# Table lookups in three wide groups over four PSUM banks, and the pair products of the last two tiles on TensorE in two steps

**Trace summary.** One profiled execution on the slowest core, in us unless ns is written; L12 is line 12 of the kernel. 1 busy time (PEld: TensorE's weight loads), 2 busy tenths in 40 slices (PEclk: granted clock), 3 DMA queues, 4 the chain that ended last, 5 costly groups with the idle time before them and its releaser, 6 DMA issues.

```text
span 267.1 us, 4501 instructions
## 1 busy us (share of the span) xinstructions
PE 122.3 (46%) x1936; PEld 108.1 (40%) x1936; DVE 113.8 (43%) x254; ACT 37.6 (14%) x87; POOL 95.2 (36%) x106
## 2 busy tenths in 40 slices
PE   0052200010139344211685733221599797796896
PEld 0052000010139231110675522100499697696895
DVE  4982000020289950000299930000345799159901
ACT  3910000000000000000460000000221601224102
POOL 4877777775000057776000047777000000002000
PEclk9998555555575955555595955555589989999599
DMA  6699400000000001000002100000004030003000
GB/s 220 209 400 392 146 7 6 7 7 6 0 4 0 2 4 7 9 7 7 0 2 59 52 4 6 7 6 6 4 2 102 10 77 1 2 2 71 9 0 0
DMA packets 7709, 12.44 MB, mean 47 GB/s; under 512 B 2655, under 2 KB 5715, under 8 KB 7562
## 3 DMA queue, kind: packets, MB, share of 16 engines
q1 hardware_dynamic: 3403, 8.68, 9.6%
q0 software_dynamic: 3168, 0.98, 3.9%
q10 hardware_dynamic: 1119, 2.50, 3.0%
HBM read 9.73 MB, written 0.03 MB: 37 GB/s over the span
## 4 chain that ended last, share of the span: by engine, by line
PE 30%; issue 23%; DVE 21%; another core or an unknown queue 18%; DMA 3%; ACT 2%; SPq 2%; ACTq 1%; DVEq 0%
PE ps_h L601 10%; PE ps_gram L575 10%; DVE onehot L403 9%; DVE pairs L414 4%; PE ps_gram L601 4%; PE ps_h L617 3%; PE ps_look L554 2%; DMA tbl<-in_small_tbl 2%; DVE tbl L386 2%; DVE gram L467 1%; SPq L191 1%; DMA z<-gram 1%; DVE tbl L391 1%; DVE emb_t L446 1%
## 5 line engine op out<-in xcount | busy, mean ns | idle before, releaser
L258 POOL DMA_INDIRECT emb_b<-in_tbl,ids x96 | 93.0, 969 | 92.2 <-DVE emb_t L446 61.6
L554 PE MATMUL ps_look<-tbl,onehot 128*128 128x96 bf16 x472 | 35.5, 249 | 75.9 <-DVE onehot L403 40.9
L554 PEld LDWEIGHTS ps_look<-tbl,onehot 128*128 128x128 bf16 x472 | 31.4, 123 | 79.7 <-issue 49.1
L575 PE MATMUL ps_gram<-emb_t 16*50 16x50 f32 (+1 forms) x1024 | 28.7, 234 | 60.5 <-issue 50.2
L403 DVE TENSOR_SCALAR onehot<-id_all,iota_f 128x512 bf16<-128x512 f16 (+1 forms) x108 | 32.0, 363 | 47.1 <-PE ps_look L554 33.5
L575 PEld LDWEIGHTS ps_gram<-emb_t 16*50 16x50 f32 (+1 forms) x1024 | 20.5, 129 | 68.7 <-issue 66.0
L302 ACT ACTIVATE gram<-ps_gram 50x400 f32<-50x400 f32 (+1 forms) x40 | 19.1, 479 | 184.3 <-PE ps_gram L575 181.5
L467 DVE COPY gram<-ps_gram 42x336 f32<-42x336 f32 (+1 forms) x24 | 12.6, 527 | 52.6 <-PE ps_gram L575 47.9
L601 PE MATMUL ps_h<-z,w 128*128 128x128 f32 (+2 forms) x264 | 34.8, 296 | 0.6 <-ACT z L316 0.6
L601 PEld LDWEIGHTS ps_h<-z,w 128*128 128x128 f32 (+2 forms) x264 | 33.5, 210 | 1.2 <-issue 0.9
L414 DVE TENSOR_REDUCE pairs<-ps_look 128x128 f32<-128x384 f32 (+1 forms) x24 | 14.0, 588 | 36.2 <-remote 35.0
(11 more groups left out here) (34 smaller groups left out, 42.8 us busy)
## 6 DMA issues: line engine op xcount, KB each, us to landing
id_all<-id_scratch SPq DMA_DIRECT2D x4, 832.0 KB, 4.5
w<-in_w_slots SPq DMA_DIRECT2D x1, 2816.0 KB
emb_b<-in_tbl,ids POOLq DMA_INDIRECT x96
tbl<-in_small_tbl ACTq DMA_DIRECT2D x2, 400.0 KB, 5.0
z<-gram SPq DMA_DIRECT2D x7, 112.0 KB
tbl<-in_small_tbl ACTq DMA_DIRECT2D x3, 256.0 KB, 5.9
w<-in_W_top SPq DMA_DIRECT2D x1, 512.0 KB
z<-gram SPq DMA_DIRECT2D x4, 98.0 KB
```

Of the source, the lines that this page charges most:

```text
L258: pool.indirect_dma_start(out=emb_b[:, t % 2, k, 0:DIM], out_offset=None, in_=a[f"tbl_{BIG[k]}"], in_offset=bass.IndirectOffsetOnAxis(ap=i ...
L554: last = pe.matmul(ps_look[n % 2][:, 2 * PARTS * k:2 * PARTS * (k + 1)], lhsT=onehot[:, c % OH_RING, k, :], rhs=tbl3[:, at:at + 2, :, :].r ...
L575: last = pe.matmul(ps_gram[q][64 * half:64 * half + fields, n * fields:(n + 1) * fields], lhsT=e, rhs=e, start=True, stop=True)
```

**Old kernel.**

| what | value |
|---|---|
| median of 3 runs | 269.76 us |
| the profiled execution | 268.92 us, span 267.1 us |
| mean granted TensorE clock in it | 0.706 of full |
| busy in the span: TensorE, VectorE, ScalarE, GpSimd | 122.3, 113.8, 37.6, 95.2 us |
| one indirect DMA on GpSimd, mean | 969 ns; 96 of them, about 1.25 us from start to start |
| first and last gather of the first two tiles start at | 3.40 and 64.27 us |
| of the third tile | 95.83 and 124.72 us |
| of the fourth tile | 156.69 and 185.45 us |
| one comparison on VectorE, mean, 128x640 and 128x512 | 378 and 354 ns |

**Computes.**

```python
e = jnp.stack([tbl_f[ids[:, f]] for f in range(50)], axis=1)   # 512 x 50 x 16; 26 tables have 1000 or 1250 rows, 24 have 12500 or 125000
gram = jnp.einsum('bid,bjd->bij', e, e)                        # 50 x 50 per sample
z = gram[:, i_idx, j_idx]                                      # the 1225 pairs i < j
h = jnp.concatenate([z, dense_ctx], axis=1)                    # 512 x 1241
h = jnp.maximum(h @ W_top1 + b_top1, 0.0)                      # 1241 x 512
h = jnp.maximum(h @ W_top2 + b_top2, 0.0)                      # 512 x 256
y = h @ W_top3                                                 # 256 x 1
```

**Patch.** The small fields are looked up in three groups instead of six (10, 4 and 12 fields), so one comparison makes the one-hots of up to 12 fields; the ring has six entries of 12 instead of eight of 5. The partial sums go through four PSUM banks, two of which are those of the layers (of the pair products for the last tile). The order on VectorE is new: the next tile's first comparisons come ahead of a tile's last sum, and the first tile's big fields are transposed within the second tile's lookup. On TensorE a quarter of the first tile's first layer comes ahead of the second tile's pair products.

The pair products of tiles 2 and 3 are made in two passes over the samples: one with the first 38 fields, and one with 50 x 12 (tile 2) or 44 x 6 (tile 3). VectorE keeps only the products of the last six fields of tile 3. The layout of `z` (eleven slots still) and its moves are new, and GpSimd issues none of the moves any more. The core of the diff:

```diff
@@ constants
-GROUPS = [(0, 5), (5, 10), (10, 14), (14, 18), (18, 22), (22, 26)]
-GROUP = 5
+GROUPS = [(0, 10), (10, 14), (14, 26)]
+GROUP = 12
+BANKS = [(0, 5), (5, 10), (10, 14), (14, 18), (18, 22), (22, 26)]
+GROUP_BANKS = [(0, 2), (2, 3), (3, 6)]
...
-LATE = 8
-EARLY = FIELDS - LATE
-EARLY_BIG = EARLY - NS
-DOTS_FROM = 2
-CHUNKS = [(0, 8), (8, 14), (14, 16)]
+EARLY = NS + 12
+MID = EARLY + 6
+CHUNKS = [[(0, 6), (6, 10), (10, 12), (12, 20), (20, 24)]] * 3 + [[(0, 6), (6, 10), (10, 12), (12, 18)]]
+EARLY_CHUNKS = 3
+DOTS = FIELDS - MID
+HALF = QUAD // HALVES
+FIT = 512 // EARLY
+OVER = HALF - FIT
...
+SP_MOVES = [3, 4, 4, 5]
+OH_RING = 6
...
+        OUTS_ACT = [(8, 8), (4, 4), (6, 4), (6, 8)]
+        OUTS_DVE = [(0, 0), (4, 4), (6, 4), (6, 0)]
...
+        def look_bank(t, b):
+            n = (len(BANKS) * t + b) % 4
+            if n < 2:
+                return ps_look[n][:, :]
+            if t == LAST:
+                return ps_gram[n - 2][:, :]
+            return ps_h1[:, :, :].rearrange("p c n -> p (c n)") if n == 2 else ps_h2[:, :]
...
@@ sync
+            def late_move(t, k):
+                rows = LATE_AT + k if t < LAST else LATE_AT
+                sp.dma_start(z[LATE_AT * k:LATE_AT * k + rows, t % 2, LATE_SLOT:SLOTS if t < LAST else DOTS_SLOT, :],
+                             gram[0:rows, EARLY + k:FIELDS if t < LAST else MID:2, :]).then_inc(late_z_in[t], 16)
...
+            for t in range(2, TILES):
+                sp.wait_ge(layer1, 4 * (t - 1))
+                dense_to_z(t)
+                copied(t, 1)
+                moves(t)
+                copied(t, 2)
+                late_move(t, 0)
...
@@ gpsimd
-                    pool.wait_ge(turned, len(CHUNKS) * (t - 1))
-                    pool.wait_ge(turned_late, t - 1)
-                for c, (k0, k1) in enumerate(CHUNKS):
+                    pool.wait_ge(turned, chunks(t - 1))
+                for c, (k0, k1) in enumerate(CHUNKS[t]):
                     for k in range(k0, k1):
                         gather(t, k, rows_in[t][c])
-                for k in range(LATE):
-                    gather(t, EARLY_BIG + k, late_in[t][k])
-            pool.wait_ge(layer1, 4 * (LAST - 1))
-            pool.wait_ge(gram_out_act, act_outs(LAST, ROUNDS))
-            pool.wait_ge(gram_out_dve, dve_outs(LAST, ROUNDS))
-            for m in MOVES[MOVERS[LAST][0] + MOVERS[LAST][1]:]:
-                move(pool, z_in_pool, LAST, *m)
+            for k in range(DOTS):
+                gather(LAST, MID - NS + k, last_in[k])
...
@@ scalar
+            def early_out(t):
+                act.wait_ge(gram_ok, 2 * t + 1)
+                moved(t - 1)
+                for q in range(QUADS):
+                    act.activation(samples_early(q, 0), filled_early(q, 0), ACT.Copy).then_inc(gram_out_act, 1)
+                for b in range(2):
+                    act.activation(samples_over(b, 0), filled_over(b, 0), ACT.Copy).then_inc(gram_out_act, 1)
+            def late_out(t):
+                act.wait_ge(gram_ok, 2 * t + 2)
+                for half in range(HALVES if t == LAST else 1):
+                    for q in range(QUADS):
+                        act.activation(samples_late(t, q, half), filled_late(t, q, half), ACT.Copy
+                                       ).then_inc(gram_out_act, 1)
...
+            moves(0)
             gram_out(1, 0)
             gram_out(1, 1)
             moves(1)
             relu1(0)
-            gram_out(2, 0)
+            early_out(2)
+            moves(2)
             relu2(0)
-            gram_out(2, 1)
-            moves(2)
             copy_y(0)
             relu1(1)
+            late_out(2)
+            late_move(2)
             relu2(1)
             copy_y(1)
-            late_to_z(2)
-            gram_out(3, 0)
-            gram_out(3, 1)
-            moves(3)
             relu1(2)
+            early_out(LAST)
+            moves(LAST)
+            late_out(LAST)
+            late_move(LAST)
             relu2(2)
+            last_to_z(0)
             copy_y(2)
-            late_to_z(3)
-            relu1(3)
-            relu2(3)
-            copy_y(3)
+            last_to_z(1)
+            last_to_z(2)
+            relu1(LAST)
+            relu2(LAST)
+            copy_y(LAST)
...
@@ vector
+            def look_middle(t):
+                compare(t, 1)
+                sum_parts(t, 0)
+                compare(t, 2)
+                sum_parts(t, 1)
+            def look_end(t):
+                sum_parts(t, 2)
...
-            look(0)
+            compare(0, 0)
+            look_middle(0)
+            compare(1, 0)
+            look_end(0)
             turn_small(0)
+            look_middle(1)
+            turn_early(0)
+            turn_late(0)
+            compare(2, 0)
+            look_end(1)
+            turn_small(1)
+            look_middle(2)
+            compare(3, 0)
+            look_end(2)
+            turn_small(2)
+            look_middle(3)
+            look_end(3)
+            turn_early(1)
+            turn_late(1)
             dve.wait_ge(diag_ok, 1)
             dve.tensor_scalar(eye[:, :], diag_i[:, :], 0, None, ALU.is_equal).then_inc(eye_ok, 1)
-            dve.memset(dots[:, :, :, :, :], 0.0).then_inc(dots_zero, 1)
-            look(1)
-            turn_small(1)
-            turn(0)
-            turn_late(0)
-            look(2)
-            turn_small(2)
-            look(3)
-            turn(1)
-            turn_late(1)
+            dve.memset(dots[:, :, :], 0.0).then_inc(dots_zero, 1)
             gram_out(1, 0)
             gram_out(1, 1)
             turn_small(3)
-            turn(2)
-            dots_and_gram_out(2)
-            turn(3)
-            dots_and_gram_out(3)
+            turn_early(2)
+            early_out(2)
+            turn_late(2)
+            late_out(2)
+            turn_early(LAST)
+            early_out(LAST)
+            turn_late(LAST)
+            for k in range(DOTS):
+                last_dots(k)
...
@@ tensor
+            def look(t, g):
+                n = len(GROUPS) * t + g
+                b0, b1 = GROUP_BANKS[g]
+                if t == 0:
+                    pe.wait_ge(tbl3_ok, b1)
+                if len(BANKS) * t + b1 > 4:
+                    pe.wait_ge(pairs_ok, len(BANKS) * t + b1 - 4)
+                if t == LAST and g == 0:
+                    copied(0, 2)
+                for pair in range(PAIRS[g]):
+                    c = STEPS[n] + pair
+                    pe.wait_ge(onehot_ok, c + 1)
+                    for b in range(b0, b1):
+                        s0, s1 = BANKS[b]
                         for s in range(s0, s1):
+                            at = LO_AT[s] + 2 * pair
                             k = s - s0
-                            at = LO_AT[s] + 2 * pair
-                            last = pe.matmul(ps_look[n % 2][:, 2 * PARTS * k:2 * PARTS * (k + 1)],
-                                             lhsT=onehot[:, c % OH_RING, k, :],
+                            last = pe.matmul(look_bank(t, b)[:, 2 * PARTS * k:2 * PARTS * (k + 1)],
+                                             lhsT=onehot[:, c % OH_RING, s - GROUPS[g][0], :],
                                              rhs=tbl3[:, at:at + 2, :, :].rearrange("p l k d -> p (l k d)"),
                                              start=pair == 0 and k == 0, stop=pair == PAIRS[g] - 1 and s == s1 - 1)
-                        last.then_inc(onehot_used, 1)
+                    last.then_inc(onehot_used, 1)
...
+            def gram_early(t):
+                pe.wait_ge(turned_small, t + 1)
+                pe.wait_ge(turned, chunks(t) + EARLY_CHUNKS)
+                copied(t, 0)
+                def one(half, q, n, bank, at):
+                    e = emb_t[QUAD * q:QUAD * q + DIM, t % 2, HALF * half + n, 0:EARLY]
+                    return pe.matmul(bank[64 * half:64 * half + EARLY, at * EARLY:(at + 1) * EARLY],
+                                     lhsT=e, rhs=e, start=True, stop=True)
+                for n in range(OVER):
+                    for half in range(HALVES):
+                        for q in (0, 1):
+                            last = one(half, q, FIT + n, ps_look[q], n)
+                last.then_inc(over_ok, 1)
+                for n in range(FIT):
+                    for half in range(HALVES):
+                        for q in range(QUADS):
+                            one(half, q, n, ps_gram[q], n)
+                pe.wait_ge(over_ok, t - 1)
+                for n in range(OVER):
+                    for half in range(HALVES):
+                        for q in (2, 3):
+                            last = one(half, q, FIT + n, ps_look[q - 2], OVER + n)
+                last.then_inc(gram_ok, 1)
...
+            def gram_late(t):
+                rows, cols = late_fields(t)
+                pe.wait_ge(turned, chunks(t + 1))
+                copied(t, 1)
+                for n in range(HALF):
+                    for half in range(HALVES):
```

(178 more changed lines are left out.)

247 lines of the change are left out of this document (122 added, 125 removed).

**Estimate beforehand.** All 96 gathers and the crawls stay, so only work between them and waits before them shrink; the tail is bound by TensorE and grows. 10 + 4 + 2.7 - 6.5, about 10 us less: 259.5 us, range 248 to 269.

**After the run.** About level: a run takes 0.48% more time than it did.

The changed kernel takes 269.72 us (median of 34 runs, 267.64 to 271.31) against 268.89 us for the kernel before, also 34 runs: ratio 1.0048, 95% interval 1.0026 to 1.0070. 259.5 us was forecast. The profiled execution has a span of 269.4 us (before 267.1) and a mean granted TensorE clock of 0.688 (before 0.706). Where the runs of a kernel fall into two levels some per cent apart, the lower level is the one compared.

A forecast was written before the change was run, and what follows sets the result against it.

The forecast's parts named there:

- The third tile's gathers would start about 10 us earlier: Before the third tile's gathers: four banks, the reordered transpose and fewer comparisons together start them about 10 us earlier.
- the 3 us that four banks were to win during the first crawl: First stretch of gathers with TensorE slow: TensorE, stopped on two banks, gets further with four, 3 us.
- These terms: Second lookup: last sum, picking and its transpose go under the gathers, about 4 us; 13 fewer comparisons, some 2 us.
- Another 4 us ahead of the fourth tile's gathers: Lookups three and four: they give another 4 us before the fourth tile's gathers.
- A quarter of the first layer, 2.7 us, into the crawl: TensorE: 22 first-layer records, 2.7 us, move into a stretch where gathers run and TensorE is slow.
- The tail 6.5 us longer, 3.8 us with the quarter taken off: After the last gathers, bound by TensorE: extra passes add 5.5 us, last-tile waits 3, fewer turns give back 2.
- two more passes of 128 records for each tile at 1.37 us a pass: Tail pair products on TensorE: two extra passes for each of two tiles add 5.5 us.
- what the prediction put at 2 us, the turns and waits that went away: Tail: four turns fewer and shorter waits of tile 2 give back 2 us.
- The last tile's layers would wait on one another for 3 us more: Last tile: copies, moves and layers wait on one another behind the earlier 2.14 us gap, about 3 us more.
- The way in which it could end on the other side: Crawls starve VectorE and TensorE as before: only 5 us gained on comparisons, tail 9 us longer, 273 us.

**Why the prediction was wrong.**

**The outcome.** 259.5 us was forecast and the time did not fall: 269.72 against 268.89 us. The new lookups gained almost 10 us and the new tail lost 12. The main cause is the tail's pair products in runs of 256 records on TensorE instead of 128: every run broke off with a gap (1.40, 2.62, 1.98 and 0.90 us), and behind three of them the next matmuls ran at half clock. With only the lookups changed and the old tail kept, the kernel took 257.1 us in the lower two of its four runs (median of all 259.19) against 269.02 us; when that kernel made its old rounds twice in a row, it took 274.02 us; and with three of the changed kernel's four long runs cut in two by a block of first-layer matmuls, it took 263.54 us for the same matmuls, 2.6% or 7.0 us under the changed kernel by their ratios to the kernel before.

**The third tile's gathers would start about 10 us earlier: right in size, partly by luck.** They start at 86.30 instead of 95.83 us. But the 3 us that four banks were to win during the first crawl were not there: the transpose that ends the first tile's lookup starts at 77.89 us, before at 77.83. The prediction put the first crawl down to TensorE being stopped on its two banks, with VectorE idle for 28.25 us. It was the other way round: in the kernel before, TensorE had finished the second group at 20.8 us and waited 26.11 us until VectorE made its sum at 57.22. With four banks VectorE stood all the same, 15.10, 8.78, 10.58 and 3.58 us, for nothing that the trace can name, and TensorE again had only the third group done, at 31.4 us instead of 32.2. All of the gain comes after that: from this transpose to that of the big fields it is 6.5 instead of 15.6 us, since the second lookup's first comparisons were made while VectorE had been waiting, and the last sums, the picking and the second transpose went under the gathers. These terms gave 9.1 us where about 6 had been put down, which made up for the missing 3.

**Another 4 us ahead of the fourth tile's gathers: wrong, 0.3 us.** From the third tile's first gather to the fourth's it is 60.6 us, before 60.9. Comparisons did get cheaper (a lookup's 14 take about 5.9 us at 0.48, 0.26 and 0.55 us each, before 27 at about 0.29, 7.7 us), but with three groups instead of six the two engines overlap less: TensorE waits 1.82 us for a sum and 1.40 us for a comparison, and VectorE 1.93 us for TensorE, after waiting for it three times 0.45 and once 0.52 us at the start of the third lookup, where its ring of six was full. This is read from the timelines; no run tested it.

**A quarter of the first layer, 2.7 us, into the crawl: the size was right, the place was not.** It ran at 142.35 us for 2.69 us, ahead of the gathers (146.88 us), while VectorE was finishing the fourth lookup, so the tail has 22 records less.

**The tail 6.5 us longer, 3.8 us with the quarter taken off: this step failed.** It grew by 12.1 us. The prediction priced two more passes of 128 records for each tile at 1.37 us a pass, taken from a row in which such a pass stood between first-layer blocks. At that price a long run takes 2.8 us; the four took 5.4, 5.4, 4.8 and 5.4 us, 21.0 us together. The four rounds of the kernel before took 5.7 us, so 15.3 us were added where 5.5 were priced. 6.9 of them are the gaps, and 2.9 are records that were slower already ahead of the gaps, above all in the fourth run (184 records in 3.49 us, 19 ns each). Behind the runs, the second layer took 3.78, 3.78 and 3.47 us, before 2.05, 2.02 and 2.76: 4.2 us more. Against this stand the 2.7 us of the moved quarter and what the prediction put at 2 us, the turns and waits that went away: of before, waits of 1.96, 1.39 and 0.72 us and 1.70 us around the third tile's four turns are gone, 5.8 us. What is left of the 12.1 us, 1.1 us, is the balance of smaller differences.

**The last tile's layers would wait on one another for 3 us more: there was a wait of 3 us, but it was not more.** TensorE stood 2.89 us until ScalarE had made the last copies and then the second activation. But in the kernel before the same layers had waited 2.14 us for the first activation and 0.72 us for the second, 2.86 us together, so the waits hardly grew. That the new one costs time is likely all the same: with that activation ahead of the copies the kernel took 266.0 us, a ratio to before of 0.9894 (0.9800 to 0.9988) instead of 1.0048.

**The way in which it could end on the other side** said that VectorE and TensorE might starve in the crawls as before, so that only 5 us are gained ahead of the tail, with a tail 9 us longer, for 273 us. They did starve as before, but the head gained almost 10 us, after the first crawl; the tail is near the measured 12.1 us, but no reason was given for the 9. The chance of 0.07 for slower by over 1% and 0.08 for no change was too small: the tail, where TensorE was busy nearly all the time, had been priced with a rate and not with what keeps that rate up.

**What makes the gap.** What is shown is that length alone brings it on: same matmuls, shorter runs, no gap; old matmuls, longer runs, gap. That it is the supply of instructions is argued, from four things in the traces. First, the kernel with only ScalarE's order changed has the same program on TensorE, and its four runs stop after the same 165, 183, 201 and 184 records, only for other times (1.07, 1.90, 1.86 and 0.93 us against 1.40, 2.62, 1.98 and 0.90). Second, with the rounds doubled TensorE has 1024 instructions more (a matmul of two records has two weight loads too), and one of the two instruction queues moved 19 packets instead of 15 (0.31 and 0.25 MB): one packet for each 256 instructions, that is for 128 records and their weight loads. Third, each of the 14 runs of 256 records in the traces goes on 2.3 to 2.6 us after a packet of this queue, while 128 records are used up in 1.37 us; where slower matmuls follow, a packet lasts longer. Fourth, a record takes about as long with few columns as with many (183 records of 12 columns in 1.79 us, 128 of 42 in 1.37 us), so something other than the columns sets the rate. No run changed the supply itself.

The Trainium skill, page "Runtime: NRT & Kernel Launch", section "Instruction fetch mechanics", says that an engine's instructions come in 16 KiB blocks of 256 and that the crossing is mostly hidden. The packets of this trace agree in size (0.25 MB in 15); if the gaps are such crossings, they are not hidden in a run of small matmuls, where they cost 0.52 to 2.62 us each.

**The clock.** After a broken run the granted clock was 0.50 (198.4 to 202.0 us); in the kernel with the runs halved it stayed at 1.00 through the late pass and the second layer behind it (213.5 to 216.9 us). A gap is not the only thing that goes with half clock. In that kernel it was 0.50 from 190.6 us on, behind a wait of 2.23 us, and in its uncut fourth run it fell to 0.50 at about 235 us, 2 us ahead of the gap, with TensorE at work on slow records; in the changed kernel it fell within the fourth run too, at 244.5 us. These slow records are open as well: from 243.0 to 244.5 us TensorE made 28 to 31 in each 0.5 us at a granted clock of 1.00, where it had made 51 to 57 just before, and what began at 243.0 us were moves that kept the DMA engines 52 to 72% busy. No run tested a link.

The Trainium skill, page "TensorE: Matmul & The Clock Gate", part "The HAM clock gate", knows two levels, half and full; these rows agree, with 0.50 and 1.00.

**What to carry to other kernels.**

Price a block of small matmuls with the length of the run in which it will stand: here 128 records in a row went at 10.7 ns each and 256 stopped on the way for 0.9 to 2.6 us, and mostly cost the clock of what followed. Lay other, slower matmuls between such runs; when both have to be made anyway this costs nothing but the waits of a half that now comes too early (2.23 us once here). When a change has two parts that meet in only a few buffers, run one alone: here that showed 10 to 12 us of gain under an unchanged total.

**What was not expected of the hardware.**

- A run of small f32 matmuls without any wait in it stopped after 149 to 239 records for 0.52 to 2.62 us, in all 14 runs of 256 records of the tails (the four of the changed kernel, the four of the doubled rounds, and the six left whole in the three other experiments on the changed kernel). Outside the gathers, none of the runs of 120 to 136 records stopped. Where TensorE's program was the same, it stopped at the same record.
- Each such run goes on 2.3 to 2.6 us after a packet on an instruction queue.
- The gap has a price of its own behind it: 16 records of the second layer took 3.78 us at half clock, 2.02 us with the run halved.
- VectorE also stands without a nameable reason while gathers run: 15.10 and 10.58 us in the first crawl after the change, 28.25 us before it, with the sums that it was to make long ready. What stops it is open; fewer and wider instructions did not bring the end of this stretch forward.
